# Constant rows of q and k in five attention stages: written on the chip, or brought from DRAM

### What does this kernel compute?

```
q = (xq @ Wq + bq).reshape(B, Lq, nh, dh)
kv = (xkv @ Wkv + bkv).reshape(B, Lkv, 2, nh, dh)
k = kv[:, :, 0]
v = kv[:, :, 1]
scores = jnp.einsum('bqhd,bkhd->bhqk', q, k) / jnp.sqrt(jnp.float32(dh))
attn = jax.nn.softmax(scores, axis=-1)
out = jnp.einsum('bhqk,bkhd->bqhd', attn, v).reshape(B, Lq, H)
```

### What does the change do?

The constant rows are no longer set in every attention stage by VectorE (`q`) and GpSimd (`k`). The first stage of the program writes three rows (32768, 32768, 0) and the mask row, each for three heads, to DRAM once; each attention stage then fetches its constant rows by six transfers on SyncE's queue, which carry three heads each. TensorE waits for them (`rows_in`) ahead of the first ring product. Apart from that, the product for the bounds follows the first lead piece and not the second, and the spread product follows the third and not the fourth.

```diff
@@ start
             nc.gpsimd.tensor_copy(g.ident_h[:, :], g.ident[:, :]).then_inc(s.const, 1)
+            pool.wait_ge(s.const, 4)
+            nc.gpsimd.memset(b.crow[0:32, :, :].bitcast(F32), TWO_BIG).then_inc(s.const, 1)
+            pool.wait_ge(s.const, 5)
+            nc.gpsimd.memset(b.crow[32:33, :, :].bitcast(F32), 0.0).then_inc(s.const, 1)
...
-            sp.dma_start(g.mask_row, b.mrowh[:, :]).then_inc(s.mask_out, 16)
+            sp.dma_start(g.mask_row, b.mrowh[:, :, :]).then_inc(s.mask_out, 16)
+            sp.wait_ge(s.const, 6)
+            sp.dma_start(g.const_rows[0:2], b.crow[0:2, :, :]).then_inc(s.mask_out, 16)
+            sp.dma_start(g.const_rows[2:3], b.crow[32:33, :, :]).then_inc(s.mask_out, 16)
@@ attention, sync
-            sp.wait_ge(s.q_rows, 2)
-            sp.wait_ge(s.k_rows, 4)
-            if mask_row is not None:
-                for o in (0, TILE2):
-                    for r in range(HB):
-                        sp.dma_start(b.k[o + MASKROW:o + MASKROW + 1, r, 0:n], mask_row).then_inc(s.mask_in, 16)
+            for o in (0, TILE2):
+                sp.dma_start(b.q[o + MASKROW:o + MASKROW + 1, :, :], g.const_rows[0:1, :, 0:QROWS]).then_inc(s.rows_in, 16)
+                sp.dma_start(b.k[o + MROWS:o + ROWS, :, :], g.const_rows[0:2, :, 0:NT * P]).then_inc(s.rows_in, 16)
+                if mask_row is None:
+                    sp.dma_start(b.k[o + MASKROW:o + MASKROW + 1, :, :], g.const_rows[2:3, :, 0:NT * P]).then_inc(s.rows_in, 16)
+                else:
+                    sp.dma_start(b.k[o + MASKROW:o + MASKROW + 1, :, 0:n], g.mask_row).then_inc(s.rows_in, 16)
@@ attention, gpsimd
-            for o in (32, 96):
-                nc.gpsimd.memset(b.k[o:o + 32, :, :].bitcast(F32), TWO_BIG).then_inc(s.k_rows, 1)
-            pool.wait_ge(s.k_rows, 2)
-            for i, o in enumerate((32, 96)):
-                nc.gpsimd.memset(b.k[o:o + 1, :, :].bitcast(F32), 0.0).then_inc(s.k_rows, 1)
-                pool.wait_ge(s.k_rows, 3 + i)
@@ attention, tensor
-            for at in range(2):
-                lead_piece(at)
+            lead_piece(0)
             pe.wait_ge(s.wabs, 1)
             pe.wait_ge(s.xmax, 2)
...
             mm.then_inc(s.bounds, 1)
+            lead_piece(1)
             lead_piece(2)
-            lead_piece(3)
             pe.wait_ge(s.step, 7)
             nc.tensor.matmul(b.acc[:, 0:3], g.ones[0:1, :], b.v8[0:1, 4:7], start=True, stop=True).then_inc(s.spread, 1)
-            for at in range(4, FIRST):
+            for at in range(3, FIRST):
                 lead_piece(at)
-            if mask_row is not None:
-                pe.wait_ge(s.mask_in, 32 * HB)
+            pe.wait_ge(s.rows_in, 6 * 16)
@@ attention, vector
-            for o in (32, 96):
-                nc.vector.memset(b.q[o:o + 32, :, :].bitcast(F32), TWO_BIG).then_inc(s.q_rows, 1)
```

More of the change, by code:

```diff
@@ L158, in start @@
                              "done", "ctx_stats", "ctx_aggr", "mask_done", "mask_out"] + STAT_SEMS,
-               [("cst", [P, CT, 6], F32), ("mcol", [P, CT], mybir.dt.uint8), ("mrow", [1, CTX], mybir.dt.uint8), ("mrowh", [1, CTX], F16)]) as (s, b, block):
+               [("cst", [P, CT, 6], F32), ("mcol", [P, CT], mybir.dt.uint8), ("mrow", [1, CTX], mybir.dt.uint8), ("mrowh", [1, HEADS, CTX], F16), ("crow", [33, HEADS, TOK], F16)]) as (s, b, block):
         @block.sync
@@ L176, in _ @@
             sp.wait_ge(s.mask_done, 2)
-            sp.dma_start(g.mask_row, b.mrowh[:, :]).then_inc(s.mask_out, 16)
-            sp.wait_ge(s.mask_out, 16)
+            sp.dma_start(g.mask_row, b.mrowh[:, :, :]).then_inc(s.mask_out, 16)
+            sp.wait_ge(s.const, 6)
+            sp.dma_start(g.const_rows[0:2], b.crow[0:2, :, :]).then_inc(s.mask_out, 16)
+            sp.dma_start(g.const_rows[2:3], b.crow[32:33, :, :]).then_inc(s.mask_out, 16)
+            sp.wait_ge(s.mask_out, 48)
             sp.wait_ge(s.small_in, 32)
@@ L215, in _ @@
             nc.vector.tensor_scalar(g.keep[:, :], b.mcol[:, :], -1.0, 1.0, ALU.mult, ALU.add).then_inc(s.mask_done, 1)
-            nc.vector.tensor_scalar(b.mrowh[:, :], b.mrow[:, :], MASKED, None, ALU.mult).then_inc(s.mask_done, 1)
+            nc.vector.tensor_scalar(b.mrowh[:, :, :], b.mrow[:, :].unsqueeze(1).broadcast_to([1, HEADS, CTX]), MASKED, None, ALU.mult).then_inc(s.mask_done, 1)
             dve.wait_ge(s.ctx_in, 32)
@@ L412, in plan @@
     return groups, order
+HEADS = 3
 def attention(nc, g, name, n, out, kvT, xT, ranges, w, bias, brow, group, part, v_all, keep=None, mask_row=None, also=()):
@@ L440, in attention @@
     pieces = pieces[:FIRST] + [pieces[at] for at in mixed]
-    PB, HB = 4, 3
+    PB, HB = 4, HEADS
     groups, order = plan(NT, JOBS, CHUNKS, [(at, 2 if pieces[at][0] == "block" else 1) for at in range(FIRST, len(pieces))])
@@ L448, in attention @@
     with stage(nc, name, ["wabs", "xmax", "xstep", "bounds", "step", "spread", "ready", "evac", "hi_early", "lo_early", "hi", "lo", "v_set",
-                          "q_rows", "k_rows", "mask_in", "k_in0", "k_in1", "k_in2", "q_in0", "q_in1", "q_in2", "q_in3", "q_in4", "q_in5", "m_in", "consts", "v_in",
+                          "rows_in", "k_in0", "k_in1", "k_in2", "q_in0", "q_in1", "q_in2", "q_in3", "q_in4", "q_in5", "m_in", "consts", "v_in",
                           "scores", "probs", "pv", "acc_out", "ring_in", "ring_out", "neg_max", "split", "rsum"],
@@ L490, in load_first @@
         def load_first(eng, o):
-            eng.wait_ge(s.q_rows, 2)
-            eng.wait_ge(s.k_rows, 4)
             eng.wait_ge(s.hi_early, HALF // 2)
@@ L1521, in program @@
                    ("st", [P, TT, 6], F32), ("mv", [P, TT, 2], F32), ("sd", [P, TT], F32), ("rs", [P, TT], F32)]
-        scratch = [("mask_row", [1, CTX])]
+        scratch = [("mask_row", [1, HEADS, CTX]), ("const_rows", [3, HEADS, TOK])]
         g = named([n for n, _, _ in lasting] + [n for n, _ in scratch],
```

### What did one profiled run look like?

How to read it: one execution, slowest core, us unless ns; L and a number is a source line. 1 busy time by engine, 2 the same in 40 slices (tenths; PEclk the granted TensorE clock), 3 DMA queues, 4 the chain that set the end, 5 groups by cost and what they waited for, 6 DMA issues and landing times. The chain is left out here.

```text
span 4354.4 us, 84485 instructions
## 1 busy us (share of the span) xinstructions
PE 4080.7 (94%) x32618; PEld 1615.1 (37%) x32618; DVE 3222.0 (74%) x4710; ACT 3073.6 (71%) x5269; POOL 171.9 (4%) x230
## 2 busy tenths in 40 slices
PE   6899999999998999998899998979999997999989
PEld 3233336545563222224333334632222233333346
DVE  6899974431036999997699995169999976999960
ACT  2899991211114999996599995139999974999961
POOL 1000000000002000000200000020000002000000
PEclk9999998999998999999999999989999998999999
DMA  2000000010001000000100001010000000000000
GB/s 69 12 20 16 16 21 26 1 57 0 0 8 21 18 14 17 18 13 9 22 17 16 19 13 36 1 28 16 14 18 18 13 9 18 19 17 16 16 22 20
DMA packets 87677, 78.62 MB, mean 18 GB/s; under 512 B 42516, under 2 KB 75749, under 8 KB 87276
## 3 DMA queue, kind: packets, MB, share of 16 engines
q1 hardware_dynamic: 86316, 72.12, 7.1%
q10 hardware_dynamic: 960, 1.10, 0.2%
HBM read 27.30 MB, written 2.10 MB: 7 GB/s over the span
## 5 line engine op out<-in xcount | busy, mean ns | idle before, releaser
L728 ACT ACTIVATE L3sat_p<-L3sat_s,L3sat_alpha 128x512 f32<-128x512 f32 x1024 | 613.2, 691 | 21.2 <-PE L3sat_s L642 20.9
L728 ACT ACTIVATE L2sat_p<-L2sat_s,L2sat_alpha 128x512 f32<-128x512 f32 x1024 | 613.2, 691 | 20.9 <-PE L2sat_s L642 20.6
L830 DVE TENSOR_REDUCE L2sat_mx<-L2sat_ring 128x2 f32<-128x1024 f32 x512 | 592.0, 1217 | 39.1 <-PE L2sat_ring L622 34.6
L830 DVE TENSOR_REDUCE L3sat_mx<-L3sat_ring 128x2 f32<-128x1024 f32 x512 | 592.0, 1218 | 36.6 <-PE L3sat_ring L622 32.1
L728 ACT ACTIVATE L2cat_p<-L2cat_s,L2cat_alpha 128x512 f32<-128x512 f32 (+1 forms) x832 | 505.6, 690 | 17.5 <-PE L2cat_s L642 12.2
L728 ACT ACTIVATE L3cat_p<-L3cat_s,L3cat_alpha 128x512 f32<-128x512 f32 (+1 forms) x832 | 505.6, 690 | 16.6 <-PE L3cat_s L642 11.4
L728 ACT ACTIVATE L0at_p<-L0at_s,L0at_alpha 128x512 f32<-128x512 f32 (+1 forms) x832 | 505.5, 690 | 15.4 <-PE L0at_s L642 10.5
L830 DVE TENSOR_REDUCE L2cat_mx<-L2cat_ring 128x2 f32<-128x802 f32 x512 | 480.1, 987 | 42.8 <-PE L2cat_ring L622 29.9
L830 DVE TENSOR_REDUCE L3cat_mx<-L3cat_ring 128x2 f32<-128x802 f32 x512 | 479.7, 986 | 42.5 <-PE L3cat_ring L622 29.7
L830 DVE TENSOR_REDUCE L0at_mx<-L0at_ring 128x2 f32<-128x802 f32 x512 | 479.8, 987 | 40.6 <-PE L0at_ring L622 27.9
L653 PE MATMUL L3sat_acc<-L3sat_p,L3sat_v 128*32 128x256 f32 x4096 | 329.0, 393 | 2.0 <-ACT L3sat_p L728 1.8
(11 more groups left out here) (509 smaller groups left out, 4952.7 us busy)
## 6 DMA issues: line engine op xcount, KB each, us to landing
L2sat_k<-L2s_part SPq DMA_DIRECT2D x93, 64.0 KB, 2.3
L3sat_k<-L3s_part SPq DMA_DIRECT2D x93, 64.0 KB, 2.3
L0at_k<-L_part SPq DMA_DIRECT2D x93, 50.0 KB, 2.2
L2cat_k<-L2c_part SPq DMA_DIRECT2D x93, 50.0 KB, 2.2
L3cat_k<-L3c_part SPq DMA_DIRECT2D x93, 50.0 KB, 2.2
L_w<-in_L_xcond_e_w SPq DMA_DIRECT2D x3, 1536.0 KB, 11.3
L0at_q<-L_part SPq DMA_DIRECT2D x189, 16.0 KB, 1.8
L2sat_q<-L2s_part SPq DMA_DIRECT2D x189, 16.0 KB, 1.8
```

The costliest lines, as they stand in the source:

```text
L728: nc.scalar.activation(b.p[0:rows, tile_at % PB, u, :], b.s[0:rows, unit % 3, :], ACT.Exp, scale=b.alpha[0:rows, 2:3]).then_inc(s.probs, 1)
L830: nc.vector.tensor_reduce(b.mx[:, gr.job % 2, gr.at:gr.at + gr.count], b.ring[:, gr.bank:gr.bank + gr.count, 0:WIDE], AX.X, ALU.max).then_ ...
```

### How long did it take before?

| what | before |
|---|---|
| median of 3 runs | 4354.61 us |
| the profiled execution, its time | 4356.16 us |
| its span | 4354.4 us |
| busy TensorE, VectorE, ScalarE, GpSimd | 94%, 74%, 71%, 4% |
| first projection product of L0, L2s, L2c, L3c starts at | 49.73, 1308.29, 2068.74, 3594.72 us |
| spread product of L0, L2s, L2c, L3c starts at | 60.06, 1320.25, 2078.58, 3611.70 us |
| memset of 32 rows of `q` on VectorE, two in a stage | 1.338 us each |
| memsets of `k` on GpSimd, four in a stage with 1601 keys | 2.17 us each |

### Faster or slower?

The edit hardly moved the run time (-0.45%).

| | before | after |
|---|---|---|
| median | 4354.61 us (5 runs, 4351.64 to 4363.02) | 4336.36 us (5 runs, 4334.54 to 4342.29) |
| span of the profiled execution | 4354.4 us | 4334.6 us |
| busy TensorE, VectorE, ScalarE, GpSimd | 4080.7, 3222.0, 3073.6, 171.9 us | 4074.4, 3203.3, 3074.7, 130.0 us |

The ratio is 0.9955, with a 95% interval of 0.9942 to 0.9969: faster by 18 us, 0.45%.

The account below looks back on a forecast made before the run. TensorE, 94% busy, was taken to bound the kernel, waiting for the scale at each attention stage's head. Stage gains 2.9 + 4.2 + 2.4 + 4.2 + 1.3 = 15 us gave 4339.5 us, between 4335 and 4348.

Parts of the forecast that it names:

- GpSimd's memsets hold VectorE's small steps: Head of L2s: the spread product's 2.11 us wait is GpSimd's; VectorE's two-element step takes 2.68 us, ending with `k` memsets.
- VectorE's memsets delay the bounds: Head of each attention stage: the change takes away two memsets of `q` of 1.34 us ahead of `xmax`.
- The spread product 7.4 us after the first projection: Stage head: spread can start then if VectorE's chain, 2.2 us unhindered, fits under pieces two and three, 3.67 us.
- The earlier product for the bounds: Stage head on TensorE: the bounds follow piece one and the spread piece three; no separate gain given.
- The six transfers come in time: Ahead of the ring: the six transfers have over 15 us before the ring needs their rows.
- the way to a slower end: All five stages: single-partition rows land late, hold the ring 3 us past its present start; 15 us, 4370 us; slower 0.03.
- The sizes of the terms: Gains at the five stage heads: 2.9, 4.2, 2.4, 4.2 and 1.3 us, 15 us in sum.
- The 0.3 us taken off in L2s for a late piece: Lead of L2s: 0.3 us off the gain for a piece that TensorE then brings late.
- the moved piece: L3c: `xmax` comes 3.1 us sooner, but one piece fewer (1.84 us) covers the wait; gain 1.3 us.
- the longer mask row fits into the wait for the context: First stage: VectorE's longer mask row lies off the path, inside its wait for the context; no cost charged.

### Why was the prediction right?

The change made the kernel 18 us faster (4336.36 against 4354.61 us, ratio 0.9955); 4339.5 us were predicted, between 4335 and 4348. The main cause: the memsets at the head of each of the five attention stages (L0, L2s, L2c, L3s and L3c) delayed the scale that ScalarE needs before it can evacuate anything. In the changed kernel the lead of a stage, from the first projection to the first row-maximum product, is 2.2 to 5.0 us shorter, 17.5 us in all. With the constant rows brought from DRAM and the old order on TensorE the leads were 14.8 us shorter, so the memsets make up most of it and the order 2.7 us.

- **GpSimd's memsets hold VectorE's small steps.** This was read from one coincidence: a step on two elements took 2.68 us and ended with a memset of GpSimd. It held. With those four memsets alone put back into the changed kernel, into a tile that nothing reads, the kernel went back to 4353.06 us; the same step again took 2.67 us and ended with a memset, while a reciprocal and a reduction beside it kept their 0.15 and 0.67 us. No semaphore ties the two engines there, so it is neither data nor a wait of the program that holds the step. By the Trainium skill, "SBUF — State Buffer", section "Who interferes with whom", VectorE shares one pair of SBUF ports with GpSimd, `tensor_scalar` is among the operations that can take it, by entering a two-port mode, whoever issues first keeps it for the whole instruction while the other blocks, and on trn2 `tensor_reduce` never contends. The trace agrees on these two operations, and on a step that began while a memset ran and ended with it (0.59 us in L2s). The step of 2.67 us and its memset both start at 1314.23, so which of them issued first is not shown.
- **VectorE's memsets delay the bounds.** The scale is worked out from a product for the bounds, which needs the largest input magnitudes (`xmax`) of VectorE, and VectorE set its two memsets first. With these two alone put back (1.34 us each), the product for the bounds waited 2.37 us in L2s and the kernel took 4350.36 us. Right.
- **Each kind of memset alone costs most of the gain.** 16.7 and 14.0 us put back singly make 30.7 us, against 18.3 us for the whole change. In the trace of the kernel before the two overlap, the memsets of VectorE running while GpSimd's did; and they were put back beside the new order, which has one piece fewer to cover a wait for `xmax`. How much each of these makes of the difference no run isolates. The prediction reckoned with the scale's new place and not with a sum of memsets, so it was not led astray by this.
- **The spread product 7.4 us after the first projection.** This product hands the scale to all partitions. Measured 7.3 us in L0, L2s, L2c and L3s: VectorE's chain (2.15 us in L2s) does fit under two projection pieces (3.70 us).
- **The earlier product for the bounds.** It was predicted together with the rest. With the order alone changed the kernel took 4353.24 us (ratio 0.9995, 0.9985 to 1.0004), with the rows alone brought from DRAM and the old order 4341.83 us (0.9967, 0.9956 to 0.9978). In the leads the order gains 0.4 to 1.7 us in the four stages where nothing delays `xmax`, and costs 1.7 us in L3c, where two reductions of 3.5 us do; the interval overlaps that of the whole change (0.9942 to 0.9969), so the times alone don't show it.
- **The six transfers come in time.** That their rows land late and hold the first row-maximum product was the way to a slower end that the prediction named. In the trace after, the DMA engines have begun the last packet of a stage's head 6.1 us after the first projection or sooner in every stage, and move next to nothing then until keys and queries are loaded; that product comes 19 to 27 us after the first projection, and the last wait before it (0.55 to 1.07 us) is for the data of queries or for ScalarE.
- **The sizes of the terms.** 2.9, 4.2, 2.4, 4.2 and 1.3 us were predicted for L0, L2s, L2c, L3s and L3c, 15.0 in all; measured 3.2, 4.6, 2.5, 5.0 and 2.2, 17.5 in all. The 0.3 us taken off in L2s for a late piece did not show: the spread product came 4.63 us sooner and the first row-maximum product 4.58. L3c was mis-sized because the moved piece was charged in full: `xmax` let the product start 3.4 us sooner, while the two pieces between product and spread cost only 1.2 us more than the piece and the short piece that stood there before. L3s had lost more than the wait before the change: behind it, 12 projection matmuls took 7.11 us at a mean granted clock of 0.76, against 5.42 in L2s.
- **The step that failed: the longer mask row fits into the wait for the context.** It does not. The row takes 5.13 us and not 0.97 and ends at 22.5 us, where the two kernels with the short row had the context at 20.95 and 21.57; the next stage starts at 27.95 us and, in the kernel before, at 26.48. All four kernels with the long mask row start that stage between 27.75 and 27.95, the two with the short one at 26.48 and 27.11, so it costs 0.6 to 1.5 us. A second loss of 1.0 us ahead of L0 comes with transposes at a lower clock (2.93 us at 1.00 before, 4.47 at 0.65 after). It does not follow the change: with VectorE's memsets put back into the changed kernel they take 2.93 us, and with the order alone changed, on the old first stage, 4.54.
- **What is luck.** The total came within 3.2 us of the forecast while its parts did not: by the two traces the leads gained 2.5 us more than the forecast's 15.0, 2.5 us were lost ahead of L0, and 4.8 us were gained behind the leads; the last two were not foreseen.
- **What stays open.** Behind the leads the two traces differ by these 4.8 us, some parts up, some down, and single executions differ there by as much: one such stretch, from the first row-maximum product (ring) of L0 to the first projection of L2s, takes 1233.4 to 1241.2 us in the traces of the six kernels, without regard to the memsets. The largest single part is 4.4 us between the first ring product and the first weighted values of L2s (57.6 us before, 53.2 after). The rows below show it. With the order alone changed the time is 53.2 us too, and with the rows alone, on the old order, 54.8 behind a wait of 2.68 us; so in L2s it goes with the order and the wait and not with the memsets alone, and no run here isolates it.

Stretches of TensorE behind the first ring product of L2s, before (us, busy time, granted clock, DMA share, GB/s):

```profile
1329.30:1332.30 3.00, 1.83 (x5) 1.00 0.84 90
1332.30:1335.30 3.00, 1.53 (x4) 0.65 0.59 101
1335.30:1338.30 3.00, 3.00 (x9) 0.50 0.29 55
1338.30:1341.30 3.00, 3.00 (x8) 0.50 0.10 27
1341.30:1344.30 3.00, 3.00 (x10) 0.64 0.08 24
```

and after:

```profile
1328.00:1331.00 3.00, 2.04 (x7) 1.00 0.71 94
1331.00:1334.00 3.00, 3.00 (x15) 1.00 0.51 92
1334.00:1337.00 3.00, 3.00 (x15) 1.00 0.09 26
```

Before, TensorE stood idle for 2.63 us ahead of that product, for the first queries, and then worked at the lower of its two clock levels (0.50, 1.2 GHz) for some 9 us; after, it waited 0.96 us and kept the higher one (1.00, 2.4 GHz).

### What carries over to other kernels?

A small operation that takes microseconds is a sign: look for what ends at the same moment on GpSimd, above all a memset, even if nothing in the program links the two. Constants that are the same in every stage can be written to DRAM once and fetched, six transfers a stage here, as long as their consumer is far enough behind. And before an order is changed to bring a product forward, see that its operand is there sooner too: alone, the order brought nothing here.

### What did the runs show of the hardware?

- VectorE's TENSOR_SCALAR on two elements is held until the GpSimd memset running beside it ends, up to 2.68 us; RECIPROCAL, SCALAR_TENSOR_TENSOR and TENSOR_REDUCE passed under the same memsets in 0.15, 0.13 and 0.67 us.
- A GpSimd memset costs by the length of its row and not by its partitions: 2.65 us for 32 x 3072 elements in the first stage after, 2.69 us for 1 x 3072.
- A TENSOR_SCALAR from uint8 to float16 over a row read three times (4803 elements) took 5.13 us, where the row read once (1601) took 0.97: 5.3 times as long for 3 times the elements. No run separates the repeated reading from the length.
